# Overwritten matmuls in the waits of TensorE at five places of a two-layer transformer kernel

**Trace summary.** How to read it: one execution, slowest core, us unless ns; L and a number is a source line. 1 busy time by engine, 2 the same in 40 slices (tenths; PEclk the granted TensorE clock), 3 DMA queues, 4 the chain that set the end, 5 groups by cost and what they waited for, 6 DMA issues and landing times.

```text
span 1942.7 us, 52182 instructions; the slowest of 8 cores (1928.0 to 1942.7 us)
## 1 busy us (share of the span) xinstructions
PE 1739.6 (90%) x19118; PEld 784.8 (40%) x19118; DVE 1073.9 (55%) x1740; ACT 1496.9 (77%) x2189; POOL 465.5 (24%) x317
## 2 busy tenths in 40 slices
PE   4999998999987989989889899898887899999996
PEld 2444444333332333333333333333445555566653
DVE  5655547576544244632356333553682677777773
ACT  2332257989998999999999999999226788888872
POOL 4000001121201000020000200002110477777774
PEclk9999999999999999999999999999999899999998
DMA  8323131312141010020100204004705111111101
GB/s 109 87 44 46 31 61 35 80 48 56 45 150 64 4 51 23 21 83 5 51 16 28 83 2 100 2 34 126 152 12 108 45 39 46 45 46 46 46 34 44
DMA packets 72103, 104.24 MB, mean 54 GB/s; under 512 B 29857, under 2 KB 54561, under 8 KB 70578
## 3 DMA queue, kind: packets, MB, share of 16 engines
q1 hardware_dynamic: 45186, 66.72, 10.6%
q0 software_dynamic: 26672, 34.18, 10.0%
HBM read 96.20 MB, written 22.02 MB: 61 GB/s over the span
## 4 chain that ended last, share of the span: by engine, by line
PE 38%; ACT 32%; DVE 15%; issue 12%; ACTq 1%; POOL 1%; DMA 1%; DVEq 0%; POOLq 0%
ACT TE L844 27%; PE PALL L1269 11%; PE PALL L1440 9%; PE PALL L1282 3%; PE PALL L1319 3%; PE PALL L1477 2%; PE PALL L1341 2%; PE PALL L1407 1%; ACT TY L859 1%; PE PALL L1358 1%; PE PALL L1487 1%; PE PALL L1458 1%; DVE SMALL L1216 1%; DVE TY L1136 1%; DVE TY L1141 1%
## 5 line engine op out<-in xcount | busy, mean ns | idle before, releaser
L844 ACT ACTIVATE TE<-PALL 128x1024 bf16<-128x1024 f32 x1088 | 1033.7, 1023 | 47.6 <-PE PALL L1282 42.4
L1282 PE MATMUL PALL<-TE,TY 64*128 64x512 bf16 (+1 forms) x2560 | 426.8, 354 | 101.4 <-ACT TE L844 100.5
L1319 PE MATMUL PALL<-TE,TY 128*32 128x512 bf16 (+1 forms) x4608 | 338.2, 369 | 3.6 <-DVE TY L1132 1.5
L1282 PEld LDWEIGHTS PALL<-TE,TY 64*128 64x128 bf16 x2560 | 121.7, 93 | 415.3 <-issue 412.5
L1300 PE MATMUL PALL<-TE,TY 128*32 128x256 bf16 x4096 | 201.7, 274 | 0.0
L859 ACT ACTIVATE TY<-PALL,SMALL 128x384 bf16<-128x384 f32 x272 | 155.6, 582 | 26.9 <-DVE SMALL L1177 26.7
L692 POOL TENSOR_TENSOR TX<-TX 128x1024 f32<-128x1024 f32 x17 | 40.1, 2357 | 554.5 <-DVE TY L1040 554.5
L1132 DVE TENSOR_SCALAR TY<-PALL,BIASB 128x512 f32<-128x512 f32 (+1 forms) x40 | 26.8, 671 | 245.7 <-PE PALL L1300 219.0
L784 ACT ACTIVATE TX<-PALL,BIASB 128x512 f32<-128x512 f32 (+1 forms) x80 | 50.5, 652 | 142.3 <-PE PALL L1269 142.2
L1300 PEld LDWEIGHTS PALL<-TE,TY 128*32 128x32 bf16 x4096 | 110.4, 97 | 112.8 <-issue 6.0
L1177 DVE TENSOR_REDUCE SMALL<-PALL 128x2 f32<-128x768 f32 x136 | 129.8, 955 | 41.1 <-PE PALL L1465 30.1
(11 more groups left out here) (150 smaller groups left out, 2457.7 us busy)
## 6 DMA issues: line engine op xcount, KB each, us to landing
TE<-WOD SPq DMA_DIRECT2D x5, 2048.0 KB, 7.9
TX<-XST SPq DMA_DIRECT2D x17, 512.0 KB, 3.3
TY<-Y2SP POOLq DMA_DIRECT2D x17, 512.0 KB, 3.4
YOUT<-TY SPq DMA_DIRECT2D x17, 512.0 KB, 2.6
TE<-FWD SPq DMA_DIRECT2D x4, 2048.0 KB, 8.0
Y2SP<-TY SPq DMA_DIRECT2D x17, 256.0 KB, 2.0
TE<-XF POOLq DMA_DIRECT2D x8, 512.0 KB, 8.8
TY<-XF POOLq DMA_DIRECT2D x8, 512.0 KB, 8.3
```

The source lines that it names most:

```text
L844: s.activation(EXPS(m), PB(2 * (m % 2), 0, 1024), AF.Exp, scale=0.125).then_inc(*up("exp", m))
L1282: op = t.matmul(PB(2 * (m % 2) + hh, x * w, w), KB(c, (s * k + x) * 128, 128, 64 * hh, 64), QB(c, 0, w, 64 * hh, 64), start=True, stop=Tru ...
L1319: t.matmul(PB(6, 0, w)[p0:p0 + width, :], VB((s + d) * k + x, 128 * c + p0, width), EXPS(m + d)[:, a:a + w], start=(first and d == 0 and x ...
```

**Old kernel.**

| what | value |
|---|---|
| time, median of 3 runs | 1945.5 us (1942.68 to 1949.63) |
| the profiled execution: its time, span of its slowest core | 1944.48 us, 1942.7 us |
| spans of the 8 cores | 1928.0 to 1942.7 us |
| granted TensorE clock of the 8 cores | 0.981 to 0.986 |
| busy share of the span: TensorE, ScalarE, VectorE, GpSimd | 90%, 77%, 55%, 24% |
| chain of work that ended last: TensorE, ScalarE, VectorE, issue | 38%, 32%, 15%, 12% |

**Computes.**

```python
# layer 0: attention whose projections are quaternion products; feed-forward with quantized operands
x = _layernorm(x + quat_linear(softmax(q @ k.T * scale + c) @ v, oW, ob))
x = _layernorm(x + mx_quantize(x) @ mx_quantize(weight).T + bias)
# layer 1: 16 heads in two groups, window of 256 keys; then a gated feed-forward
x = _layernorm(x + (softmax(q @ k_win.T) @ v_win) @ Wo + bo)
xr, xk = mix(x, x_prev, mu_r), mix(x, x_prev, mu_k)
x = _layernorm(x + sigmoid(xr @ W_r.T) * (square(relu(xk @ W_k.T)) @ W_v.T))
```

**Modification.** A helper issues `count` matmuls into a PSUM bank that is free and that a later matmul with `start=True` overwrites. It is called ahead of a wait at the start of phase A (18 matmuls of 512 columns), ahead of the transposes (4 of 512 columns) and of the feed-forward (5 of 512) of each chunk of the last tile, ahead of layer 1 (4 of 384) and of its third group of scores (9 of 384), ahead of the first slice's transposes after the norm (14 of 384), and in the last slice ahead of `r` (20 of 384) and `v` (10 of 384). For this some waits change places: `free` of the bank now comes ahead of the wait for the data.

```diff
+            def spare(b, count, lhsT, rhs):
+                for _ in range(count):
+                    t.matmul(PB(b, 0, rhs.shape[-1]), lhsT, rhs, start=True, stop=True, skip_group_check=True)
+
+            t.wait_ge(*at("kneg"))
+            spare(7, 18, KTB(1, 0, 0, 0), bview(TE, 24576, 512))
             for u, (kind, i, h) in enumerate(UNITS):
...
                     t.wait_ge(*at("x%d" % (i % 2), i))
-                if u == 0:
-                    t.wait_ge(*at("kneg"))
-                elif u == 1:
+                if u == 1:
                     t.wait_ge(*at("cv"))
...
                     elif name == "t":
-                        t.wait_ge(*at("quant", T, j))
                         t.wait_ge(*at("idb"))
                         b_ = w_bank(j) if T == "w" else 4
                         free(b_)
+                        if T == NT - 1:
+                            spare(b_, 4, IDB, XLAST[:, 0:512])
+                        t.wait_ge(*at("quant", T, j))
...
                         if part[0] == 0:
                             t.wait_ge(*at("wld", T, "f"))
+                            if T == NT - 1:
+                                free(5)
+                                spare(5, 5, IDB, XLAST[:, 0:512])
                             t.wait_ge(*at(TEV(T), T, j))
...
+            free(4)
+            t.wait_ge(*at("band"))
+            spare(4, 4, IDB, BAND)
             t.wait_ge(*at("y2sp", *LASTB))
-            t.wait_ge(*at("band"))
...
                 if name == "s":
                     p, = k
+                    if 8 * t_ + p == 2:
+                        spare(4, 9, IDB, BAND)
...
-                    else:
-                        t.wait_ge(*at("n3", t_))
-                    free(b_)
+                    free(b_)
+                    if name == "xt":
+                        if t_ == 0:
+                            spare(b_, 14, IDB, BAND)
+                        t.wait_ge(*at("n3", t_))
...
                 elif name == "r":
                     nh, = k
+                    if t_ == NSL - 1 and nh == 0:
+                        free(6)
+                        spare(6, 20, IDB, BAND)
...
                 else:
                     nh, = k
+                    if t_ == NSL - 1 and nh == 0:
+                        free(6)
+                        spare(6, 10, IDB, BAND)
```

**Effect.** Run time stayed within half a per cent, up by 0.47%.

The changed kernel took 1953.23 us in the median of 17 runs, the kernel before 1942.68 us; the ratio is 1.0047 with a 95% interval of 1.0035 to 1.0059, about 9 us (the ratio leaves out runs in which the cores of one die ran slower than the others). The profiled execution took 1951.53 us; its cores span 1938.4 to 1949.7 us.

What follows compares the result with a forecast made beforehand. The prediction took the slow part of TensorE's real matmuls as the limit on what could return. Its terms summed to 9.4 us, or 1936; taking 2 us off that return gave 1938 us, range 1930 to 1946.

Steps and rivals of the forecast that it cites:

- waits that the filling misses: Whole kernel: 2 us taken off the sum returned, because the clock can still fall in waits left unfilled.
- the change keeps it multiplying in those waits: All filled places: TensorE multiplies while waiting, no work leaves the path, and only the slow part of real matmuls can return.
- End of the last slice: Two groups of 16 matmuls take 5.02 and 5.30 us on the path: 3.3 us returned, less about 0.5.
- 0.5 was forecast: Last slice: cost of 20 spare matmuls at 0.16 us outlasting a wait of 2.69 us, about 0.5 us.
- Last tile: 16 matmuls take 5.30 us against 3.5, a second group loses similarly; with VectorE busy 20.82 of 24 us, 1.5 us returned.
- Start of layer 1: Start of the second layer: TensorE needs 10.4 us at full clock, but ScalarE's softmax sets the pace; 2.5 us returned.
- Start: Kernel start: first 64 matmuls take 16.54 us and should take 13.95; 2.6 us returned, 18 spare ones ending before the input.
- The way to a slower kernel: Half-rate spare matmuls: 20 take 6.4 us in a 2.69 us wait, 18 end 3.8 us late; some 1952 us; slower 0.06.

**Why the prediction was wrong.**

The prediction was 1938 us: from 1945.5 us a sum of 9.4 us returned, less 2 us for waits that the filling misses. The kernel became 9 us slower.

**The main cause.** At the places that lose time the added matmuls stand behind the waits, or reach beyond their end, and lie on TensorE's path with their own length. Measured between the same instructions, in medians of the 8 cores, the changed kernel loses 4.7 us in the last slice of layer 1, 2.9 us in the last tile of layer 0 and 1.7 us at the transposes behind layer 1's first norm, and gains 0.4 us ahead of that norm. The largest part is the last slice, 44.3 us instead of 39.6. The plan orders the two halves of `r` and `v` by these offsets, half 0 first in the pair:

```python
HALF_AT = {..., "r": (20.837, 20.148), ..., "v": (25.371, 24.937), ...}
```

Half 1 has the smaller offset and runs first. The change hangs the fill on half 0, which runs second and whose data came with half 1's. So 20 and 10 matmuls run between two ready halves: on core 5 they hold up `r` by 4.08 us (1921.52 to 1925.60) and `v` by 1.62 us (1936.25 to 1937.87). With this fill alone in the kernel before, the last slice took 44.4 us and the kernel 1.0019 times as long (1.0002 to 1.0037); with the same 30 matmuls moved to the half that runs first the slice took 37.3 us. Same work, 7.1 us apart: in the last slice the place is the cause. For the last tile and the transposes no run moved the matmuls; there the cause is read from the waits below.

**The step that failed: "the change keeps it multiplying in those waits".** The forecast took from the waits that the engine idles there, and left open for each fill which instruction of the plan is really the first behind the wait, and which event ends it. Place by place:

- *End of the last slice: 2.8 us returned was forecast, from `r` and `v` of core 3 at 5.02 and 5.30 us.* It lost 4.7. The mechanism was right: ahead of the half that runs first the same fill brought back 2.4 us in the median, `r` and `v` took 3.62 us each, and the fill delayed `r` by little: from the start of the `v` before it to `r` was 8.39 us on core 3 (1904.49 to 1912.88) against 7.98 before (1907.43 to 1915.41), 0.41 where 0.5 was forecast. But core 3 was not every core: on cores 0, 1 and 6 `r` and `v` had run at full rate without any fill, in a slice of 36.9 us, and had nothing to give back.
- *Last tile: 1.5 us returned was forecast.* It lost 2.9, and 3.0 with its fill alone in the kernel before. In the first chunk the fill did what was forecast: it lies in a wait for the data, and the first 16 matmuls of the feed-forward take 3.61 us on core 3 instead of 5.30. Nothing comes of it, because from one step of the first chunk's quantizing (line 1038) to the same step of the second's VectorE takes 13.8 us in the kernel before and in every variant. Behind it the waits end otherwise. Before the change the transposes of the second and fourth chunk waited 1.8 to 3.6 and 1.7 us for their PSUM bank (line 1055, the add that reads it, which VectorE runs right behind the quantizing), those of the third at most 1.1. The fill writes the same bank, so it can only begin where the wait ends. Timeline of TensorE in the kernel before, core 5, second to fourth chunk:

```profile
1409.59 1.01 PE L1375 MATMUL PALL<-IDB,TY 128*128 128x128 bf16 x8 [3.51 <-DVE TX L1055]
...
1426.28 0.61 PE L1375 MATMUL PALL<-IDB,TY 128*128 128x128 bf16 x8
1426.72 1.89 PE L1407 MATMUL PALL<-TY 128*128 128x512 bf16 x8
1428.45 3.62 PE L1341 MATMUL PALL<-TY 128*128 128x512 bf16 x16
...
1442.44 0.61 PE L1375 MATMUL PALL<-IDB,TY 128*128 128x128 bf16 x8 [1.68 <-DVE TX L1055]
```

  Four and five matmuls of about 0.216 us at full clock are 0.86 and 1.08 us per chunk, more where the clock had fallen (1.65 and 2.13 us in the second chunk of core 3 with this fill alone); they are added where no wait is left to take them up. The 2.9 us are what remains of them after shorter waits and faster real matmuls. The forecast had spread the waits of this stretch over all four chunks.
- *Start of layer 1: 2.5 us returned was forecast.* The first part returned 0.4 in the median (0.2 to 1.1 from core to core): the clock's mean rose, from 0.65 to 0.77 in the median, but TensorE's waits there end with ScalarE's softmax (line 859), and ScalarE is busy 17.24 of 22 us; it holds the pace more firmly than the forecast had allowed. The second part lost 1.7 in the median, at the first slice's transposes after the norm, by a fault akin to the last tile's: the bank comes late. TensorE there, kernel before (core 5) and then changed kernel (core 5):

```profile
1517.81 0.65 PE L1502 MATMUL PALL<-IDB,TY 128*128 128x128 bf16 x8 [3.17 <-DVE TY L1224]
```

```profile
1526.31 3.77 PE L1247 MATMUL PALL<-TY,IDB 128*128 128x384 bf16 x14 [2.14 <-DVE TY L1184]
1529.86 0.99 PE L1517 MATMUL PALL<-IDB,TY 128*128 128x128 bf16 x8
```

  The wait was 3.17 us, but the bank comes free only 2.14 us into it, so 1.03 us were left for matmuls that hold the transposes back for 3.55 us (1526.31 to 1529.86). On the four cores where the 14 run at full rate they take 2.27 us and the stretch loses 0.8; on the other four, as here, 3.4 to 3.6 us and 2.6.
- *Start: 2.6 us returned was forecast.* The matmuls did speed up, 32 in 7.07 us where 64 had taken 16.54, and little or nothing came of it: on core 5 it was 16.86 us from the input to the third unit before (24.63 to 41.49) and is 17.26 after (25.72 to 42.98), because TensorE then waits for VectorE's bias sums and read-outs. From the last of the bias sums (line 960) to the first read-out (line 1011) VectorE's stream takes 8.87 us on core 5 in both kernels. Six cores show the two waits, and there the third unit follows 17.3 to 19.0 us behind the input (16.7 to 18.5 on all cores before). On the two whose input came last (26.63 and 28.05 us) TensorE waits for neither and it is 15.2 and 15.3 us, so some 2 us come back behind a late input. At the first softmax of layer 0 the kernels are 0.1 us apart in the median of the cores, which differ among themselves by some 5 us. The slow matmuls had hidden VectorE's work; the forecast priced the matmuls and not what was next in line. No run took this place alone.

**The other side.** The way to a slower kernel that the prediction named, with 1952 us (its two terms, 3.7 and 3.8 us, make 1953), was that the fill itself runs at half rate: the 20 matmuls outlast their wait, and the 18 at the start delay the input's first matmul. The time came out near that, but for another reason. On core 3, with the last slice's fill alone, the 20 ran at full rate (3.25 us from their first to the next half, 0.1625 each) and still cost all of it. In the changed kernel the 20 took 3.8 to 4.3 us, of which at most 1.0 can be laid to a slow clock, and at its start the first matmul of every core still waited for the input behind the 18, by 0.2 to 5.2 us. The Trainium skill's page "TensorE: Matmul & The Clock Gate" gives, under "Wait — 56ns, not 53.3ns?", columns over 2.4 GHz plus about 2.5 ns from start to start for matmuls at the full clock, by which 162.5 ns is the estimate for 384 columns; the trace agrees with its 0.1625 us.

**What to carry to other kernels.**

In this kernel a filled wait gave back more than 0.4 us of the median at one place only, ahead of the last slice's first halves, where a variant of the change put the fill. Three questions would have told it from the others, and all three can be read before building. Is the fill's instruction the first one behind the wait in the real program order (here a planned order ran half 1 first)? Does the wait end with data, and not with the buffer that the fill itself writes? And is what the fill takes beyond the wait less than what it gives back (0.4 against 2.8 us at the last slice, on cores whose clock falls)? Then ask what waits next: a stretch in which the neighbour is as busy (VectorE at the start and in the last tile's first chunk, ScalarE in the softmax) gave back 0.4 us of the median or nothing. Short waits inside a busy stretch are better looked at chunk by chunk than as a sum, and a loss read from one core should be looked up on the others.

**What the hardware showed besides.**

A slow clock can cost nothing. Before the change the `v` ahead of the last slice took 5.30 us, partly at half rate, on core 3 and 3.61 us on core 5, and the wait for GpSimd behind it was 2.69 us on core 3 and 4.72 on core 5. TensorE in the kernel before, core 5:

```profile
1897.25 3.61 PE L1440 MATMUL PALL<-TY 128*128 128x512 bf16 x16 [0.45 <-POOL TY L760]
1905.59 6.15 PE L1440 MATMUL PALL<-TY 128*128 128x512 bf16 x16 [4.72 <-POOL TY L751]
```

From the start of the one to the start of the other it is 8.34 us on core 5 and 7.98 on core 3 (1907.43 to 1915.41): the wait ends with GpSimd's mix (line 751), not with `v`. What follows a wait is not told by its length alone. `r` took 6.15 us on core 5 behind 4.72 us of waiting and 5.02 on core 3 behind 2.69, but 3.61 on core 1 behind 2.71. TensorE in the kernel before, core 3 and then core 1:

```profile
1907.43 5.30 PE L1440 MATMUL PALL<-TY 128*128 128x512 bf16 x16 [0.54 <-POOL TY L760]
1915.41 5.02 PE L1440 MATMUL PALL<-TY 128*128 128x512 bf16 x16 [2.69 <-POOL TY L751]
```

```profile
1898.72 5.27 PE L1440 MATMUL PALL<-TY 128*128 128x512 bf16 x16 [0.54 <-POOL TY L760]
1906.70 3.61 PE L1440 MATMUL PALL<-TY 128*128 128x512 bf16 x16 [2.71 <-POOL TY L751]
```

So the half rate fell on the first of the two groups (core 1), on the second (core 5) or on both (core 3), and on the first of them it cost nothing.
